# Pairwise local weights: value products two token tiles behind the scores, with a third room for the exponentials

## The edit

Tile u's value product is issued behind the scores of tile u+2 rather than u+1, so TensorE's loop has one step more. The exponentials have three rooms of S columns, taken in turn, in the place of two; the third lies in columns of `work` that this stage left free. The exponential of tile v waits for the value product and the sum of tile v-3 rather than v-2. The scores' PSUM banks, the weighted scores and the tanh keep two rooms, and the order of the other engines' lists is as it was.

```diff
+        def weights_of(v):
+
+            return work[:, (4 + v % 3) * S:(5 + v % 3) * S]
...
             for v in range(B * KT):
                 t = v % KT
-                blk = work[:, (4 + v % 2) * S + t * P:(4 + v % 2) * S + (t + 1) * P]
+                blk = weights_of(v)[:, t * P:(t + 1) * P]
                 pool.wait_ge(l_e, v + 1)
                 nc.gpsimd.tensor_tensor(blk, blk, c_("offdiag"), ALU.mult).then_inc(l_p, 1)
...
                 act.wait_ge(l_th, v + 1)
-                if v >= 2:
-                    act.wait_ge(l_pv, v - 1)
-                    act.wait_ge(l_acc, v - 1)
-                nc.scalar.activation(work[:, (4 + v % 2) * S:(5 + v % 2) * S],
-                                     work[:, (2 + v % 2) * S:(3 + v % 2) * S], ACT.Exp).then_inc(l_e, 1)
+                if v >= 3:
+                    act.wait_ge(l_pv, v - 2)
+                    act.wait_ge(l_acc, v - 2)
+                nc.scalar.activation(weights_of(v), work[:, (2 + v % 2) * S:(3 + v % 2) * S], ACT.Exp).then_inc(l_e, 1)
...
-                    wt = work[:, (4 + u % 2) * S:(5 + u % 2) * S]
+                    wt = weights_of(u)
                     dve.wait_ge(l_p, u + 1)
...
-            for v in range(B * KT + 1):
+            for v in range(B * KT + 2):
                 if v < B * KT:
                     b = v // KT
                     if v >= 2:
...
-                if v:
-                    u = v - 1
+                if v >= 2:
+                    u = v - 2
                     b = u // KT
                     pe.wait_ge(l_p, u + 1)
                     for half in range(2):
                         ins = mm(bank(4 + CB * b + half), zr[:, u, :],
-                                 work[:, (4 + u % 2) * S + half * CH:(4 + u % 2) * S + (half + 1) * CH],
-                                 u % KT == 0, u % KT == KT - 1)
+                                 weights_of(u)[:, half * CH:(half + 1) * CH], u % KT == 0, u % KT == KT - 1)
                     ins.then_inc(l_pv, 1)
```

## The computation

```python
def _L1_attn_a_ref(x, W, b):
    EPS = 1e-07
    def _loc_weights(steps):
        idx = jnp.arange(steps)
        location = jnp.abs(idx[None, :] - idx[:, None]).astype(jnp.float32)
        return 1.0 / (location + EPS) * (location != 0).astype(jnp.float32)
    steps = x.shape[1]
    x_tran = jnp.matmul(x, W) + b
    weights = jnp.einsum('bsd,btd->bst', x_tran, x)
    lw = _loc_weights(steps)
    weights = jnp.exp(jnp.tanh(weights * lw))
    off_diag = 1.0 - jnp.eye(steps, dtype=weights.dtype)
    weights = weights * off_diag
    weights = weights / (jnp.sum(weights, axis=-1, keepdims=True) + EPS)
    return jnp.matmul(weights, x)
```

## Where the time went without the edit

| what | before |
| --- | --- |
| median of 3 runs (lowest to highest) | 1045.05 us (1036.54 to 1049.42) |
| the profiled execution's own time, its span | 1040.65 us, 1038.5 us |
| PE busy, share of the span | 941.5 us, 91% |
| ACT, DVE, POOL busy | 540.7, 533.6, 146.3 us |
| the stage: first scores to the denominators | 510.67 to 577.94 us of the span |
| chain of waits, 512 to 586 us: PE's share | 51.5% |
| multiply L1566, sum L1580 (DVE), mean of one | 1.225, 1.217 us |
| tanh L1066, exponential L1072 (ACT), mean of one | 1.056, 1.057 us |
| diagonal L774 (POOL), mean of one | 0.454 us |

### Profiler output for the unedited kernel

How to read it: one execution, slowest core, us unless ns; L and a number is a source line. 1 busy time by engine, 2 the same in 40 slices (tenths; PEclk the granted TensorE clock), 3 DMA queues, 4 the chain that set the end, 5 groups by cost and what they waited for, 6 DMA issues and landing times.

```text
span 1038.5 us, 23939 instructions
## 1 busy us (share of the span) xinstructions
PE 941.5 (91%) x10552; PEld 431.6 (42%) x10552; DVE 533.6 (51%) x870; ACT 540.7 (52%) x767; POOL 146.3 (14%) x164
## 2 busy tenths in 40 slices
PE   7488979899999988868899799998999999999998
PEld 4366743423333335753333344434333333344443
DVE  4356624623333266565456545556666666523554
ACT  6034536589999956443645551236454554555121
POOL 4101020331001003110011040000223233004000
PEclk9789989989999998797999899999999999999999
DMA  7653140010000000000000026400000000001641
GB/s 210 204 144 104 51 169 0 0 43 2 2 2 2 2 1 2 4 4 1 1 0 0 1 62 151 116 1 0 2 2 2 3 2 2 0 1 31 161 127 52
DMA packets 16479, 43.23 MB, mean 42 GB/s; under 512 B 4812, under 2 KB 5260, under 8 KB 14700
## 3 DMA queue, kind: packets, MB, share of 16 engines
q1 hardware_dynamic: 16376, 41.71, 14.6%
HBM read 36.91 MB, written 4.55 MB: 40 GB/s over the span
## 4 chain that ended last, share of the span: by engine, by line
PE 77%; ACT 9%; DVE 5%; issue 3%; DMA 3%; SPq 2%; POOL 0%; DVEq 0%; POOLq 0%
PE ps L1612 76%; ACT nrr L800 1%; ACT nrr L802 1%; DMA stf<-aux 1%; ACT nsq L793 1%; DMA scr_q<-work 1%; ACT work L1072 1%; SPq L578 1%; DVE stf L1580 1%; SPq L572 1%; ACT work L873 0%; ACT nrr L810 0%; DMA stf<-scr_k 0%; ACT nrr L807 0%; DVE mxq L1233 0%
## 5 line engine op out<-in xcount | busy, mean ns | idle before, releaser
L1612 PE MATMUL ps<-rq,stf 32*64 32x512 f32 (+4 forms) x4096 | 206.1, 452 | 14.0 <-issue 11.0
L1612 PE MATMUL ps<-work,vbuf 64*32 64x96 f32 (+6 forms) x3712 | 193.9, 370 | 4.8 <-issue 4.4
L1612 PE MATMUL ps<-hz,wsb 128*128 128x512 f32 (+1 forms) x352 | 157.9, 603 | 5.0 <-ACT nsq L826 2.5
L933 ACT ACTIVATE work<-ps 128x1024 f32<-128x1024 f32 x144 | 139.5, 1022 | 14.3 <-PE ps L1612 10.7
L1612 PEld LDWEIGHTS ps<-rq,stf 32*64 32x64 f32 x4096 | 94.3, 138 | 119.1 <-issue 96.0
L1612 PEld LDWEIGHTS ps<-work,vbuf 64*32 64x32 f32 (+1 forms) x3712 | 69.3, 114 | 115.0 <-issue 65.6
L995 ACT ACTIVATE work<-ps 128x1024 f32<-128x1024 f32 x72 | 73.6, 1024 | 75.7 <-PE ps L1612 75.7
L1612 PEld LDWEIGHTS ps<-hz,wsb 128*128 128x128 f32 (+1 forms) x352 | 61.9, 188 | 82.9 <-issue 69.0
L1314 DVE TENSOR_TENSOR work<-work,csb 128x1024 f32<-128x1024 f32 (+1 forms) x40 | 40.7, 1018 | 97.3 <-ACT work L933 96.8
L1041 ACT ACTIVATE work<-ps 128x512 f32<-128x512 f32 x48 | 28.7, 597 | 117.2 <-PE ps L1612 117.2
L1612 PE MATMUL ps<-work,wsb 128*128 128x512 f32 (+1 forms) x176 | 87.0, 603 | 2.7 <-DVE work L1527 2.7
(11 more groups left out here) (194 smaller groups left out, 1168.5 us busy)
## 6 DMA issues: line engine op xcount, KB each, us to landing
stf<-scr_w SPq DMA_DIRECT2D x32, 256.0 KB, 4.5
stf<-scr_w SPq DMA_DIRECT2D x64, 128.0 KB, 3.4
stf<-scr_k SPq DMA_DIRECT2D x12, 204.0 KB
stf<-scr_q SPq DMA_DIRECT2D x12, 192.0 KB
wsb<-in_w SPq DMA_DIRECT2D x1, 2192.0 KB, 11.0
rq<-in_rq SPq DMA_DIRECT2D x2, 1024.0 KB, 8.2
scr_q<-work SPq DMA_DIRECT2D x6, 256.0 KB, 5.3
scr_k<-work SPq DMA_DIRECT2D x6, 256.0 KB, 5.8
```

The source lines that it names most:

```text
L933: nc.scalar.activation(probs_of(n)[:, 2 * k:2 * k + 2].rearrange("p h s -> p (h s)"), two(slot(2 * n + k)), ACT.Exp, scale=SCALE).then_inc ...
L1612: return nc.tensor.matmul(o, l, r, start=start, stop=stop, skip_group_check=True)
```

## On the chip

New time over old: 0.9885, so faster.

The kernel with the change takes 1033.37 us (median of 20 runs, 1024.53 to 1058.69), the kernel before 1044.97 us beside it (median of 20, 1036.54 to 1051.9). Two of the 20 runs of the change (1040.51 and 1058.69 us), more than 1.5% above its fastest, count as disturbed and are left out of the ratio. The ratio is 0.9885, with a 95% interval of 0.9862 to 0.9908: 12.0 us faster, 9.6 to 14.4.

A forecast was written before the change was run, and what follows sets the result against it. TensorE was taken to set the stage's pace; savings of 5.9, 1.7, 0.7 and 1.2 us made 9.5 us, from 1045.05 to about 1035.5 us. The range was 1027 to 1042 us, set mainly by the spread of earlier runs.

The forecast's parts named there:

- a bubble: TensorE, every two tiles: a chain of some 4.1 us against 3.44 us of cover; 7.72 us where four groups need 6.88.
- Seven bubbles of 0.85 us: TensorE's repeated waits for a tile's value product, from 533.94 on: removing them was to save 5.9 us.
- 0.7 us at the end: TensorE's last wait of 1.46 us: tile 14's value product was to lie in it and take away 0.7 us.
- 1.7 us in the fill: Stage start: the third score group was to run inside TensorE's 2.45 us wait, saving 1.7 us.
- The clock after the fill: Granted TensorE clock of 0.66 over 5 us, worth 1.7 us: probably gone with a shorter idle time before it, counted at 1.2 us.
- The third room: Buffer for the exponentials: was to take away the exponential's wait for the sum of two tiles before; no size of its own.
- The other side: Rival: gapless matmuls draw a granted clock of 0.8 over the remaining 29 groups, costing 12.5 us, ending at about 1048 us.
- the four terms: The predicted savings in the stage: 5.9 us steady, 1.7 us at its start, 0.7 us at its end, 1.2 us from the clock.

## Looking back

### Why the prediction was right

The prediction gave 1035.5 us, in a range of 1027 to 1042, and forecast 9.5 us faster. Measured were 1033.37 us against 1044.97, ratio 0.9885 (0.9862 to 0.9908), by which 12.0 us were won. In the traces the stage between first scores and denominators lost 10.31 us, from 67.27 to 56.96. The rest of the 12.0 us is within the interval of the ratio (9.6 to 14.4 us), and the traces show no further gain.

**The main cause is the lag of two tiles: it gives TensorE enough work to cover the chain from a tile's scores to its value product.** With the value products two tiles behind, but two rooms for the exponentials as before, the stage took 56.97 us and the kernel 1032.49 us against 1044.12, ratio 0.9896 (0.9862 to 0.993): the whole gain.

- *In each two tiles TensorE has a bubble, a stretch without work: multiply, tanh, exponential and diagonal of a tile take 4.1 us, and the value group and score group issued meanwhile cover only 3.44 us.* Right. The trace of before shows 4.01 us from the end of the scores (537.66) to the value product (541.67). Two tiles took that chain and the value group and score group behind it, 4.01 + 3.72 = 7.73 us. With four groups as cover they take 6.87 us, and TensorE does not wait. Of the 0.86 us between the two, 0.59 are idle time of TensorE, near the difference of chain and cover (4.01 - 3.44). The rest is about 0.18 us by which the next group starts before the scores are done (537.48 and 537.66), and 0.10 us by which the first group behind a wait costs more (1.82 us in the place of 1.72). When the diagonal's clearing was left out, the chain was 0.53 us shorter and two tiles took 7.2 us, with the order of the lists and the rooms as before.
- *Seven bubbles of 0.85 us, 5.9 us, and 0.7 us at the end.* Right. Seven times the 0.86 us is 6.0 us, and the last wait fell from 1.46 to 0.59 us, by 0.87. With the lag of two, but with the wait before the first value product (the fill's) put back, the stage was 60.27 us, 7.00 less than before, which is about the sum of the two. The prediction put tile 14's product into the last wait; that product stood behind the last scores before too, and the one that the lag adds there is tile 13's.
- *1.7 us in the fill, where the third score group runs inside the wait for the first value product.* Right: the wait fell from 2.45 to 0.74 us with the value product at the same place, 1.71 us.
- *The clock after the fill, worth 1.7 us, probably goes with the shorter wait, counted at 1.2.* Right in mechanism, sized with caution: all of it went, 1.70 us. In the kernel before, TensorE was idle for 2.45 us; then the granted clock was 0.66 over 5 us, and the next two groups took 3.03 and 2.21 us, where they take 1.82 and 1.72 with the change. In that kernel the stretch from 518.80 to 520.80 shows 0.50 (1.2 GHz) and the one from 520.80 to 522.80 shows 1.00 (2.4 GHz). Matmuls that nobody reads, put into that wait of the kernel before, cut the idle time to 0.74 us, kept the clock at 1.00 and shortened the stage by 1.67 us. With an idle time of 2.54 us put back into the changed kernel the granted clock fell to 0.71 over 5 us; with 1.85 us, where the diagonal's clearing was left out, it stayed at 1.00. This agrees with the Trainium skill, page "TensorE: Matmul & The Clock Gate", section "Part 1: The HAM clock gate", by which the clock has two states, set by "how busy the PE has been recently".
- *The third room takes away the exponential's wait for the sum of two tiles before.* This step was wrong, though it carried no term of the sum: that wait held nothing up. The chain of waits of the kernel before names a sum as the exponential's releaser, but that sum is the one of the tile before (538.82 + 1.22 us, for the exponential at 540.03), for which the exponential does not wait. The sum of two tiles before had ended at 535.75, over 4 us earlier; what the exponential waited for is its own tanh (538.94 + 1.06 us). With the third room, but the value products one tile behind as before, the stage took 67.20 us and the kernel 1045.82 us against 1044.12, ratio 1.0016 (0.9984 to 1.0047): nothing.
- *The other side: gapless matmuls draw a lower clock.* It did not happen. In the 45 us in which TensorE ran without a gap (516.80 to 561.72) the granted clock was 1.00.

So the four terms, forecast as 5.9, 0.7, 1.7 and 1.2 us, measured 6.0, 0.9, 1.7 and 1.7 us, which is the 10.3 us of the stage.

### What to carry to other kernels

Where one engine both starts a chain and takes up its end, compare the length of the chain with the work that stands between the two in that engine's list; if the chain is longer, TensorE's idle time is about the difference (here 0.59 us in each two tiles), and the whole loss is read from start to start (0.86 us). Another step of lag removed it here, where the longer cover (6.87 us) exceeds the chain (4.01 us) and every engine's work for one tile is shorter than the pace that is left (2.44 us on VectorE against 3.43). Another buffer without the lag gives nothing if no wait on a buffer ends last; whether the lag needs one is read from when the buffer comes free (here 0.66 us before it was wanted). The chain of waits infers its releasers, and something that merely ends at the same moment can be named: before you count on one, look in the program for which tile's work the instruction waits, and in the timeline when that ended.

### What the runs showed of the hardware

A gain from the clock in one stage need not show in the whole time. With the matmuls that nobody reads in the fill's wait, the stage was 1.67 us shorter than before, but the kernel took 1045.55 us against 1044.12, ratio 1.0002 (0.9974 to 1.003), and in the profiled execution the clock fell more behind the stage. From the denominators to the first transposes of the next layer's routing weights (L2026) it took 30.75 us in the kernel before (577.94 to 608.69) and 34.53 us with these matmuls (574.68 to 609.21), with the same instructions. The busy time by stretch, from the denominators on, first of the kernel before and then of the one with these matmuls (PEclk is the third figure from the end):

```profile
577.94:599.94 22.00, 17.40 (x75) 8.43 (x76) 10.65 (x17) 12.23 (x20) 0.00 (x0) 0.84 0.00 1
599.94:649.94 50.00, 48.83 (x129) 20.89 (x126) 24.10 (x80) 17.63 (x33) 12.80 (x10) 1.00 0.47 114
```

```profile
574.68:596.68 22.00, 17.38 (x67) 9.31 (x68) 9.42 (x14) 10.98 (x19) 0.00 (x0) 0.79 0.00 1
596.68:646.68 50.00, 48.83 (x127) 20.09 (x124) 24.46 (x80) 18.26 (x33) 12.92 (x10) 0.96 0.42 104
```

PEclk is 0.84 and 1.00 in the first, 0.79 and 0.96 in the second, though both kernels wait there for the same things. With the third room alone, and with the fill's wait put back into the change, that stretch took 32.26 us (579.19 to 611.45, 568.72 to 600.98). From there to the end it took 429.8 us in the kernel before and 433.4 us with these matmuls; but 433.4 us were also measured with the third room alone, with the fill's wait put back, and with the diagonal's clearing left out, so these 3.6 us are not bound to them. Each of these is one profiled execution, and whether the start of a stage or chance sets the clock there was not tried. It may be one reason why runs of one kernel spread by more than a per cent, and why a change of a microsecond or two is better judged by its own stage than by the whole time.
